# Two biased cross-attentions: scores and values in 32-row and 32-column pieces, and a maximum behind each half's bias addition

**Profiler page.** One profiled execution on the slowest core, in us unless ns is written; L12 is line 12 of the kernel. 1 busy time (PEld: TensorE's weight loads), 2 busy tenths in 40 slices (PEclk: granted clock), 3 DMA queues, 4 the chain that ended last, 5 costly groups with the idle time before them and its releaser, 6 DMA issues.

```text
span 2101.2 us, 33278 instructions
## 1 busy us (share of the span) xinstructions
PE 1806.6 (86%) x12050; PEld 1270.8 (60%) x12050; DVE 1112.7 (53%) x2849; ACT 888.6 (42%) x1951; POOL 478.5 (23%) x601
## 2 busy tenths in 40 slices
PE   6976175999999999997888957869999996979998
PEld 5754044577677776784456745656666654257776
DVE  7746765565564664663776658763333333142223
ACT  3434321465564563663764433322222221633433
POOL 3441101143242341443224345520000003000000
PEclk9978555999999999999999979969999998979999
DMA  6300000000000000000000012210000000000000
GB/s 245 97 24 0 0 1 0 1 2 2 1 2 1 1 2 1 2 2 1 1 1 1 1 39 76 78 43 1 31 15 15 29 1 0 1 21 21 20 20 20
DMA packets 11349, 43.00 MB, mean 20 GB/s; under 512 B 3424, under 2 KB 3552, under 8 KB 10720
## 3 DMA queue, kind: packets, MB, share of 16 engines
q1 hardware_dynamic: 11232, 41.44, 5.8%
HBM read 40.39 MB, written 1.05 MB: 20 GB/s over the span
## 4 chain that ended last, share of the span: by engine, by line
PE 71%; DVE 11%; issue 9%; POOL 6%; ACT 2%; DMA 0%; DVEq 0%; POOLq 0%; SPq 0%; ACTq 0%
PE psum L2302 11%; PE psum L1439 7%; PE psum L1393 7%; PE psum L1400 6%; PE psum L2283 5%; PE psum L2285 5%; PE psum L2290 5%; PE psum L1367 3%; DVE xn L238 2%; POOL work L561 1%; PE psum L622 1%; PE psum L1407 1%; PE psum L1448 1%; PE psum L1373 1%; POOL rstd L282 1%
## 5 line engine op out<-in xcount | busy, mean ns | idle before, releaser
L1344 POOL TENSOR_SCALAR work<-work 128x589 f32<-128x589 f32 x256 | 191.3, 761 | 390.5 <-DVE work L1549 390.5
L2302 PEld LDWEIGHTS psum<-work 128*128 128x128 f32 x2048 | 237.5, 192 | 26.8 <-issue 26.8
L1544 DVE TENSOR_SCALAR_CACHE_REDUCE work<-psum 128x589 f32<-128x589 f32 x256 | 190.9, 766 | 111.7 <-PE psum L1393 111.7
L2302 PE MATMUL psum<-work 128*128 128x128 f32 x2048 | 237.7, 275 | 0.0
L1493 ACT ACTIVATE work<-work 128x589 f32<-128x589 f32 x256 | 200.3, 790 | 50.7 <-DVE work L1544 50.3
L2331 ACT ACTIVATE work<-psum 128x512 f32<-128x512 f32 x128 | 76.4, 597 | 247.0 <-PE psum L2285 247.0
L1393 PE MATMUL psum<-work 64*128 64x384 f32 (+1 forms) x1024 | 161.9, 434 | 3.4 <-DVE work L1544 3.4
L2397 DVE TENSOR_TENSOR work<-work,psum 128x512 f32<-128x512 f32 x128 | 88.0, 688 | 133.5 <-ACT work L2331 133.2
L1439 PE MATMUL psum<-work 128*64 128x128 f32 (+1 forms) x2560 | 154.2, 275 | 0.7 <-DVE work L1555 0.4
L1439 PEld LDWEIGHTS psum<-work 128*64 128x64 f32 (+1 forms) x2560 | 138.8, 136 | 17.5 <-issue 16.1
L1501 ACT COPY work<-psum 128x512 f32<-128x512 f32 x192 | 100.1, 595 | 96.4 <-PE psum L1400 96.4
(11 more groups left out here) (367 smaller groups left out, 3103.0 us busy)
## 6 DMA issues: line engine op xcount, KB each, us to landing
work<-in_bias_dram SPq DMA_DIRECT2D x32, 616.0 KB, 3.8
work<-in_experts_dram SPq DMA_DIRECT2D x8, 768.0 KB, 4.3
work<-in_experts_dram SPq DMA_DIRECT2D x8, 514.0 KB, 3.6
mats<-in_mats_dram SPq DMA_DIRECT2D x1, 2560.0 KB, 12.7
mats<-in_mats_dram SPq DMA_DIRECT2D x1, 2048.0 KB, 17.2
rows<-in_rows_dram SPq DMA_DIRECT2D x1, 1160.0 KB, 7.9
x<-in_x_dram SPq DMA_DIRECT2D x1, 1024.0 KB, 5.9
out_dram<-x SPq DMA_DIRECT2D x4, 256.0 KB, 2.4
```

What stands on the lines that cost most here:

```text
L1344: pool.tensor_scalar(probs, probs, rec_a[:, d % T, j:j + 1], 1.0, ALU.mult, ALU.mult)\
L1544: dve.tensor_scalar(pr_a[:, d % T, j, :], psum[:, scores_at(j)], -1.0, None, ALU.mult, ALU.min, accum_out=nm_a[:, d % T, j:j + 1]).then_in ...
L2302: ins_ = pe.matmul(bank(4 + i % 2)[:, t * P:t * P + P], h_m[:, i % 2, f, t * P:t * P + P], wts[:, e, off + f * P:off + f * P + P], start=( ...
```

**Old kernel.**

| what | value |
|---|---|
| time, median of three runs | 2102.15 us (2100.2 to 2103.45) |
| the profiled execution | 2102.93 us, span 2101.2 us |
| busy: PE, DVE, ACT, POOL | 1806.6, 1112.7, 888.6, 478.5 us |
| mean granted clock of TensorE | 0.915 of full speed |
| first attention, steady part | 22 to 132 us |
| second attention, steady part | 1245 to 1390 us |
| subtractions on VectorE there (L549) | 16, 28.7 us busy |

**Reference program.**

```python
def _L0_xattn_ref(x_q, x_kv, bias, Wq, Wk, Wv, Wo, ...):     # H = 16, DK = 8
    q, k, v = split(x_q @ Wq.T), split(x_kv @ Wk.T), split(x_kv @ Wv.T)
    scores = jnp.einsum('bhqd,bhkd->bhqk', q, k) / math.sqrt(DK) + bias
    p = jax.nn.softmax(scores, axis=-1)
    o = jnp.einsum('bhqk,bhkd->bhqd', p, v)
    o = o.transpose(0, 2, 1, 3).reshape(B, S, D)
    x = x_q + o @ Wo.T
    h = jax.nn.gelu(layer_norm(x, g1, be1) @ W1.T + b1, approximate=False)
    return layer_norm(x + h @ W2.T + b2, g2, be2)

def _L2_xattn_ref(query, key, value, mask, attn_bias, Wq, bq, Wk, bk, Wv, bv, Wo, bo):
    ...
    scores = jnp.einsum('bhld,bhsd->bhls', q, k) * SCALE + attn_bias
    scores = jnp.where(mask == 0, -jnp.inf, scores)
    probs = jax.nn.softmax(scores, axis=-1)
    out = jnp.einsum('bhls,bhsd->bhld', probs, v)
    return out.transpose(0, 2, 1, 3).reshape(B, L, DIM) @ Wo + bo

x = x + jnp.tanh(g_xattn[0]) * _L0_xattn_ref(_layernorm(x), ctx, fside, ...)
...
x = x + jnp.tanh(g_xattn[2]) * _L2_xattn_ref(_layernorm(x), ctx, ctx, mask, fside, ...)
```

**Patch.** Both attentions are unrolled over 16 tiles. Keys are spread over 4 heads, not 16; four score products read 32 query rows each. Values are spread into 32-column groups, four of which write 32 rows of one bank, already transposed; three more products per group, against a 0/1 matrix, give the sums, so that the division works on 128x128 and the transpose of the output goes. One half's subtraction is folded into ScalarE's exponential (eight instructions, one per head), the other half's stays on GpSimd. VectorE takes each maximum behind its own addition. Bias and mask are loaded four deep; the matrices of later stages are loaded between them. Queries of all batches are projected at the start and copied by ScalarE.

```diff
 def attend_sync(sp, use, done):
-    # per batch and tile t: wait s_read of tile t-2, load bias (and mask) into slot t % 2;
-    # all later matrices behind tile 1
+    for n in range(NT):
+        if n >= 4:
+            sp.wait_ge(s_added, use * 2 * NT + 2 * (n - 4) + 2)
+        sp.dma_start(bias_s[:, n % 4:n % 4 + 1], ins["bias"][n:n + 1]...).then_inc(bias_in[n % 4], 16)
+        ...
+        if use == 0 and 3 < n < 3 + len(MAT_PARTS):
+            load_matrices(sp, n - 3)
 def attend_pool(pool, step, use, done):
-    for u in range(U):
-        if by_pool(use, u):          # every half of the first attention, every other of the second
-            subtract_max(pool, g, u)
-        if use == 1 and u % 2 == 0 and u // 2 + 1 < T:
-            mask(b, g, u // 2 + 1)
+    keys(0)                          # kT x head_in_group -> Kz, 128 x 4*77
+    pool.wait_ge(kv_out, (use + 1) * B)
+    pool.memset(sc_s[:, :, HK:NCH * P], 0.0).then_inc(s_padded, 1)
+    if use == 1:
+        values_bias(pool, use, 0)
+        mask(0)
+    for b in range(1, B):
+        keys(b)
+    ...
+    for n in range(NT):
+        subtract_max(n)              # half 1 of the tile
+        if use == 1 and n + 2 < NT:
+            mask(n + 2)
+        if use == 0 and n >= 6 and n % 4 == 2:
+            power((n - 6) // 4)
 def attend_tensor(pe, use, done):
-    def scores(b, g, u):             # two products of 128 rows per half
-        for j in range(2):
-            pe.matmul(bank(2 * (u % 2) + j)[:, 0:4 * KC], qT_s[:, t * P:t * P + P], Kbd[...h:h + 4...])
+    def scores(n):                   # four products of 32 rows per tile
+        if n >= 1:
+            pe.wait_ge(s_added, first + 2 * n)
+        for g in range(4):
+            at = slice(32 * g, 32 * g + 32)
+            ins_ = pe.matmul(bank(g)[:, 0:4 * KC], qT_s[at, n * P:n * P + P], Kz_s[at, b, :], ...)
+        ins_.then_inc(s_scores, 1)
+    def turn_probs(n, half):
+        ...
+        for c in range(NCH):
+            ins_ = pe.transpose(bank(4, 2)[:, c * P:c * P + P], sc_s[:, u % 4, c * P:c * P + P], ident[:, :])
-    def av(b, g, u):
-        for c, n in enumerate(rows_of):
-            pe.matmul(bank(6)[:, 0:72], pT_s[0:n, u % 2, c * P:c * P + P], Vbd[0:n, ...])
+    def av(n):
+        for sums in range(2):
+            for r in range(3):
+                for g in range(4):
+                    half, a = divmod(g, 2)
+                    c = 2 * a + r
+                    ins_ = pe.matmul(bank(6)[32 * g:32 * g + 32, sums * P:sums * P + P],
+                                     Sm[:, a, r, :] if sums else Vm[:, b, g, r, :],
+                                     pT_s[:, 2 * (n % 2) + half, c * P:c * P + P], start=(r == 0), stop=(r == 2))
-    def turn_o(g): ...
+    for n in range(1, NT + 3):
+        if n < NT:
+            scores(n)
+        if n <= NT:
+            turn_probs(n - 1, 0)
+        if n >= 6 and n % T == 2:
+            project((n - 6) // T)
+        if 2 <= n <= NT + 1:
+            av(n - 2)
+        if n <= NT:
+            turn_probs(n - 1, 1)
 def attend_scalar(act, step, use, done):
-    for u in range(U):
-        copy_pT(g, u - 2)            # 128x512 and 104x128
-        probs(g, u)                  # one exponential of 128x616
+    def probs_by_head(n):
+        act.wait_ge(s_max, first + 2 * n + 1)
+        for h in range(HH):
+            head = sc_s[:, u % 4, h * KC:h * KC + KC]
+            ins_ = act.activation(head, head, ACT.Exp, bias=nm_s[:, u % 4, h:h + 1])
+    for n in range(NT + 1):
+        if n < NT:
+            probs_by_head(n)
+        if n >= 1:
+            copy_pT(n - 1, 1)        # 128x640
+        if n < NT:
+            probs(n)                 # half 1: one exponential of 128x616
+            copy_pT(n, 0)
 def attend_vector(dve, step, use, done):
-    # queries, prepare (spread keys and values), then per half: shift (add, maximum, and in the
-    # second attention every other subtraction), norm_o of an earlier half
+    def divide(n):
+        dve.wait_ge(s_av, use * NT + n + 1)
+        step(dve.reciprocal(sw["rec"], bank(6)[:, P:2 * P]))
+        dve.tensor_tensor(oT_s[:, t * P:t * P + P], bank(6)[:, 0:P], sw["rec"], ALU.mult).then_inc(s_oT, 1)
+    for n in range(NT + 3):
+        if n < NT:
+            add_bias(n, 0)
+            max_of(n, 0)
+            add_bias(n, 1)
+            max_of(n, 1)
+        if n in (1, 2, 3):
+            values(n)
+        if 2 <= n <= NT + 1:
+            divide(n - 2)
+        if n >= 6 and n % T == 2:
+            residual((n - 6) // T) if use else add_input((n - 6) // T)
+        if n >= 7 and n % T == 3 and use == 0:
+            norm_x1((n - 7) // T)
```

More of the change, by code:

```diff
@@ L388, in flamingo_kernel @@
[L388 to L394, removed]
@@ L395, in flamingo_kernel @@
-        U = 2 * T
+        bias_s = sw["bias"].rearrange("p (n h k) -> p n h k", n=4, h=H)
+        mask_s = sw["mask"].rearrange("p (n k) -> p n k", n=4)
+        maskf = sw["maskf"].rearrange("p (n k) -> p n k", n=4)
+        sc_s = sw["sc"].rearrange("p (n k) -> p n k", n=4)
+        nm_s = sw["nm"].rearrange("p (n h) -> p n h", n=4)
+        pT_s = sw["pT"].rearrange("p (n k) -> p n k", n=4)
+        oT_s = sw["oT"]
+        x1 = sw["x1"].rearrange("p (t d) -> p t d", t=T)
+        o_s = sw["o"].rearrange("p (n d) -> p n d", n=T)
@@ L398, in flamingo_kernel @@
+        ctx8 = sw["sc"][:, 0:B * HK].rearrange("p (b h k) -> p b h k", b=B, h=HH)
+        h_s = sw["bias"][:, 0:NF * S].rearrange("p (f q) -> p f q", f=NF)
         ctx_here = sem("ctx_here")
@@ L400, in flamingo_kernel @@
         kv_proj, kv_out, kv_bias = sem("kv_proj"), sem("kv_out"), sem("kv_bias")
[L401 to L405, removed]
-        bq_scaled = sem("bq_scaled")
[L407 to L421, removed]
+        s_keys, s_values, s_padded = sem("s_keys"), sem("s_values"), sem("s_padded")
+        s_qproj, s_q = sem("s_qproj"), sem("s_q")
+        bias_in = [sem(f"bias_in{i}") for i in range(4)]
+        mask_in = [sem(f"mask_in{i}") for i in range(4)]
+        s_maskf, s_masked = sem("s_maskf"), sem("s_masked")
+        s_scores, s_added, s_max, s_shift = sem("s_scores"), sem("s_added"), sem("s_max"), sem("s_shift")
+        s_probs, s_turned, s_pT = sem("s_probs"), sem("s_turned"), sem("s_pT")
+        s_av, s_oT = sem("s_av"), sem("s_oT")
+        s_out, s_read = sem("s_out"), sem("s_read")
+        bq_scaled = sem("bq_scaled")
+        f_var, f_rstd = sem("f_var"), sem("f_rstd")
         SMALL = ["L0_xattn", "L2_xattn", "L3_xattn"]
         rows_of = [P] * (NCH - 1) + [LASTR]
-        def need(engine, signal, value):
-            if not isinstance(value, int) or value > 0:
-                engine.wait_ge(signal.sem, value)
         def kv_pool(pool, step, use, done):
@@ L433, in kv_pool, with values_bias @@
             pool.memset(vs[:, :, NCH - 1, :], 0.0).then_inc(vs_zero, 1)
[L434 to L443, removed]
+            for a in range(2):
+                ins_ = pool.tensor_copy(Sm[:, a].rearrange("p r (j e) -> p r j e", e=DK),
+                                        head_of_key[:, 2 * a:2 * a + 3, 4 * a:4 * a + 4].unsqueeze(3)
+                                        .to_broadcast([P, 3, 4, DK]))
+            ins_.then_inc(ones_set, 1)
+        def values_bias(pool, use, b):
+            pool.wait_ge(kv_out, use * B + b + 1)
+            pool.tensor_tensor(vs[:, b], vs[:, b], row(SMALL[use] + "_bv").unsqueeze(1).to_broadcast([P, NCH, D]),
+                               ALU.add).then_inc(kv_bias, 1)
         def kv_tensor(pe, use, done):
@@ L478, in kv_scalar @@
                 act.copy(vs[:, b, 0:4, :], bank(a + 1).rearrange("p (c d) -> p c d", c=4)).then_inc(kv_out, 1)
[L480 to L515, removed]
         def load_matrices(sp, i):
@@ L524, in attend_sync @@
             sp.wait_ge(turn_done, done)
[L526 to L538, removed]
@@ new lines, in attend_sync @@
+            for n in range(NT):
+                if n >= 4:
+                    sp.wait_ge(s_added, use * 2 * NT + 2 * (n - 4) + 2)
+                sp.dma_start(bias_s[:, n % 4:n % 4 + 1], ins["bias"][n:n + 1].rearrange("a p (h k) -> p a h k", h=H))\
+                    .then_inc(bias_in[n % 4], 16)
+                if use == 1:
+                    if n >= 4:
+                        sp.wait_ge(s_maskf, n - 3)
+                    sp.dma_start(mask_s[:, n % 4:n % 4 + 1].bitcast(I32), ins["mask"][n:n + 1].rearrange("a p k -> p a k"))\
+                        .then_inc(mask_in[n % 4], 16)
+                if use == 0 and 3 < n < 3 + len(MAT_PARTS):
+                    load_matrices(sp, n - 3)
@@ new lines, in attend_pool, with keys, mask, subtract_max @@
+        def attend_pool(pool, step, use, done):
+            first = use * 2 * NT
+            def keys(b):
+                pool.wait_ge(kv_out, use * B + b + 1)
+                pool.tensor_tensor(Kz_s[:, b].rearrange("p (j k) -> p j k", j=4),
```

(216 more changed lines are left out.)

198 lines of the change are left out of this document (24 added, 174 removed).

**Forecast.** The prediction took TensorE and VectorE in turn to bound both attentions, with GpSimd in the second. Savings of 27 us and 58 us made 85 us, less 10 deducted, giving 2027 us, range 2000 to 2065.

**Effect.** Run time went down by 3.7%.

The changed kernel takes 2025.34 us (median of four runs, 2024.19 to 2026.69) where the kernel before, measured beside it, takes 2102.66 us: a ratio of 0.9634, with a 95% interval of 0.9618 to 0.9651, or 77 us less. The profiled execution has a span of 2022.8 us, 78.4 us shorter.

A forecast was written before the change was run, and what follows sets the result against it.

The forecast's parts named there:

- the path: Both attentions: it runs through TensorE and VectorE in turn, with GpSimd also on it in the second.
- TensorE was relieved: First attention: narrow score and value pieces cut TensorE from 6.5 to 3.8 us a tile; sixteen tiles save 27 us.
- VectorE leads afterwards: First attention: once TensorE falls to 3.8 us a tile, VectorE leads at 5.2 us with waits.
- the division: VectorE's division in a tile of the first attention, put at about 0.6 us.
- normalisation: VectorE's normalisation in the first attention, put at 1.1 us a tile.
- VectorE's subtractions went into ScalarE's exponentials: Second attention: 28.7 us of subtractions go from VectorE's 112 us busy time.
- its 1.2: ScalarE: an exponential in eight pieces adds an estimated 1.2 us to 3.0 us a tile, each priced near 0.27 us.
- The rest of the second attention: Second attention: from 9.1 to 5.5 us a tile for VectorE and GpSimd coupled, 16 x 3.6 = 58 us in all.
- The masks made two tiles ahead: Second attention: mask work two tiles ahead hides GpSimd's wait, while its 4.6 us a tile stay.
- The 10 us deducted: Taken off the 85 us saved, for a lower granted clock while TensorE idles more and for matrix loads between bias loads.
- The slower rival: Both attentions: pieces don't overlap, 9 us a tile; first loses 34 us, second gains nothing, 2136 us; chance of slower 0.06.

**Why the prediction was right.**

The time forecast was 2027 us, and 2025.34 us was measured, inside the range of 2000 to 2065. Of the 78 us that the profile lost, the first attention gave 23.4 us and the second 57.2 us, in the main for the reasons forecast; the equal code between took 2.2 us more. How near the total came is in part luck: several terms were mis-sized and made up for each other, one wait was left out of the path, and one rival was priced wrongly.

- **Main cause in the first attention: TensorE was relieved.** The prediction said that TensorE holds the first attention at 6.9 us a tile, and that narrow pieces cut its work from 6.5 to 3.8 us. Measured: 0.80 us of scores, 1.5 us of transposes, 1.52 us of values, 3.8 us. The stage got 23.4 us shorter (27 were forecast). With the value products in an order that hinders the overlap, and half of them issued twice, TensorE's load was 0.8 + 1.5 + 3.6 = 5.9 us a tile again, all else as changed; a tile then took 5.9 us, and 17.1 of the 23.4 us came back. The 6.9 us were too long: they divide a stretch of 110 us, and from the first addition to behind the last a tile took 6.4 us.
- **The path missed ScalarE's copy.** The prediction has the path run through TensorE and VectorE. In the kernel before, the value products of a half also waited for ScalarE's copy of the transposed probabilities, and values, transposes and copies in a row took 2.65 us, where a half took 3.0 us on average. With 32-row scores alone in the kernel before, six halves at a full clock took 17.67 us, for 18.02 us with 128-row ones, although their scores got 2.5 us shorter. So a cut in TensorE's work needn't shorten a tile of that kernel. The change also puts a tile's values two tiles behind its scores; what this distance gave wasn't tried by itself.
- **VectorE leads afterwards.** It was forecast at 5.2 us a tile; it is 80.6 / 16 = 5.0 us with VectorE busy for 95% of it. Inside, the division was mis-sized: forecast 0.6 us, measured 0.95 us of reciprocal and 0.29 of multiplication, 1.24 us together. A tile without work per batch took 4.3 us; the other 0.7 us hold that work and the waits, for which 1.4 us were forecast (1.1 of normalisation, 0.3 of waits). With VectorE's two maxima moved behind both additions the kernel took some 8 us longer, although its work is the same; only the first attention's tiles did, at a lower granted clock (0.88 for 0.94), and the cause is open.
- **Largest cause measured in the second attention: VectorE's subtractions went into ScalarE's exponentials.** The prediction counted 28.7 us of them as gone. Put back alone into the changed kernel they cost 23 us (2049.77 us); taken away alone from the kernel before they gave 23 us (2080.16 us), and 29.5 us in the second attention itself. The price on ScalarE, eight exponentials of 77 columns for one of 616, was forecast at 1.2 us and is 2.10 - 0.72 = 1.4 us a tile; eight of the 0.27 us that the prediction names, less 0.72, are 1.4 us too, so its 1.2 was a slip. ScalarE had room for it: with one exponential again, and GpSimd subtracting, the first attention took 124.2 us for 125.7, a difference smaller than that between profiles of equal code. The Trainium skill, "ScalarE: Activation LUTs", section "What ACT_TABLE_LOAD costs", gives 280 ns and 0.833 ns a column for an activation with a pointer as bias, and 93 ns of overlap between neighbours. An estimate by that page is 8 x 251 + 93 ns = 2.10 us for the eight, and the trace agrees (2.10 us).
- **The rest of the second attention.** 58 us were forecast, 3.6 us for each of 16 tiles, and 57.2 measured, in part by luck: the tiles gave 43.6 us, 2.7 each, and the other 13.6 us came ahead of the first addition (5.8 us) and behind the last one (7.8 us). About 23 of the 57.2 us are the subtractions and 12.4 came back with TensorE's load; these two were measured apart and needn't add up. The remaining 22 us were not isolated. The masks made two tiles ahead may hold some of them: VectorE's waits for the masked bias, 6.3 us before and 14.4 us with the subtractions folded alone, are gone. That was not tried by itself.
- **The 10 us deducted** for a lower granted clock and for the matrix loads were not found as such. Between the additions the clock did fall, from 0.98 to 0.94 in the first attention and from 0.92 to 0.86 in the second, but VectorE was the fuller engine there, and it waited for no transfer. What the lower clock cost wasn't isolated. Without the deduction the sum would have been 85 us less; 78.4 us less were measured in the profile, because the first attention gave 3.6 us and the second 0.8 us less than forecast, and the equal code between took 2.2 us more.
- **The slower rival was priced wrongly.** It put a pass of the value products at 0.11 us and a tile at 9 us, 2136 us in all, should the pieces not overlap. In the hindered order a pass takes 54 ns and the 48 of them 2.58 us; the kernel took 2039.08 us so. The Trainium skill, "TensorEngine Tiling (Array Packing)", section "Theoretical Speedup", puts a dimension of up to 32 at up to four times the speed. The interleaved order gains 2.58 / 1.52 = 1.7 here.

Writing out TensorE's loop by hand, another difference that might have carried the gain, is worth nothing by itself: 2102.21 us, a ratio of 0.9992 (0.9976 to 1.0009).

**What to carry to other kernels.**

Sum up each engine's work for one tile before and after, from rows: the stage lasts about as long as the fullest engine, and a cut there is worth only the way down to the next one, here from 6.4 us a tile with TensorE full to 5.0 with VectorE full. Two engines that are nearly equally full can cost more than either: with 4.9 us on TensorE and 5.0 on VectorE a tile took 5.3 us. Look also for a chain from one piece to the next that is about as long as the fullest engine's work, as a shorter product inside it then brings next to nothing (17.67 us for 18.02 in six halves). Work that a nearly full engine does can be given to the bias operand of another engine's instruction even where that costs this engine three times its time (2.10 us for 0.72), as long as it has room.

**What the runs showed of the hardware that was not expected.**

With narrower products TensorE's clock was lower. With 32-row score products alone in the kernel before, its granted clock in the first attention was 0.70 of full speed where 128-row products had 0.98. The 0.70 is a mix of the two levels, 1.2 and 2.4 GHz: 0.52 from 24 to 54 us, although TensorE counted as busy for 27.5 of these 30 us, and 1.00 from 57.7 to 75.4 us. The kernel took 2135.01 us, 33 us more than with 128-row products. In the changed kernel, with the same 32 rows, the clock stayed at 0.94. Why the one fell and the other didn't was not settled.

The order of equal products mattered by 1.06 us a tile: 48 passes that go round four column groups took 1.52 us, and 2.58 us when the passes of one group stood together.
